# A field and scan kernel: one-hot rows split between two engines, and ScalarE's work regrouped by function table

### What is the reference?

```python
amps = emb[byte_sequence]                                   # gather from 64 rows
onehot = transpose(one_hot(byte_sequence, 64))
h = gelu(conv1d(onehot, w1, b1, pad=3)); h = gelu(conv1d(h, w2, b2, pad=2))
amps = amps * sigmoid(conv1d(h, w3, b3, pad=1))             # the context
lp = locality_shapes[byte_sequence]
center = linspace(0, 1, S) + lp[..., 0] * 0.05
xd = positions[:, None, :] - center[..., None]              # B x S x P
for s in range(4):
    width = abs(lp[..., 1]) * widths[s] + 1e-5; z = xd / width[..., None]
    basis_total += exp(-0.5*z*z) * cos(pi*lp[..., 3] + 2*pi*z) * sigmoid(lp[..., 2]) * scale_weights[s]**2
field = einsum('bsp,bsd->bpd', basis_total, amps)
```

### What was edited?

The constants that the one-hot rows and the centers need move into the first transfer, and the ids and positions of batch 0 come in transfers of their own. ScalarE makes the one-hot rows of batches 0 and 3 by Abs and Relu, VectorE those of 1 and 2. Only four columns of the gathered rows are copied out of PSUM; the amplitudes are multiplied from PSUM in three operations instead of four. ScalarE does three envelopes between the two gelus, and the sines come in blocks of 5, 4, 3 and 4 tiles instead of 3, 3, 3, 3 and 4. The sigmoid of the context is made by Tanh inside the first block of sines instead of Exp, sum and reciprocal. The order on VectorE follows.

```diff
+HOT_ON_ACT = (0, 3)
 TOKEN_ORDER = (
     run("exp_table", 0) + run("square", 0) + run("envelope", 0) + run("square", 1) + run("envelope", 1)
-    + run("square", 2, 3) + run("envelope", 2) + run("amp_exponent", 0) + run("hidden1", 0, 1, 2, 3)
-    + run("wave", 0, 1, 2) + run("hidden2", 0, 1, 2, 3) + run("exp_table", 1) + run("square", 4)
-    + run("envelope", 3) + run("square", 5) + run("envelope", 4) + run("logit_rows", 0) + run("envelope", 5)
-    + run("context", 0) + run("wave", 3, 4, 5) + run("exp_table", 2) + run("envelope", 6, 7, 8)
-    + run("wave", 6, 7, 8) + run("field_out", 0) + run("exp_table", 3) + run("envelope", 9) + run("slot", 1)
-    + run("envelope", 10) + run("slot", 3) + run("envelope", 11) + run("wave", 9, 10, 11) + run("slot", 7, 10, 11)
+    + run("amp_exponent", 0) + run("square", 2) + run("hidden1", 0, 1, 2, 3)
+    + run("exp_table", 1) + run("square", 3) + run("envelope", 2) + run("square", 4) + run("envelope", 3)
+    + run("square", 5) + run("envelope", 4) + run("hidden2", 0, 1, 2, 3)
+    + run("wave", 0, 1) + run("logit_rows", 0) + run("wave", 2, 3) + run("context", 0) + run("wave", 4)
+    + run("exp_table", 2) + run("rates", 0) + run("envelope", 5, 6, 7, 8) + run("field_out", 0) + run("wave", 5, 6, 7, 8)
+    + run("exp_table", 3) + run("envelope", 9) + run("slot", 1) + run("envelope", 10) + run("slot", 3) + run("envelope", 11)
+    + run("wave", 9, 10, 11) + run("slot", 7, 10, 11)
...
+WAVES = (0, 5, 9, 12)
 DVE_ORDER = (
-    run("prepare", 0, 1) + run("constants", 0) + run("prepare", 2, 3, 4, 5) + run("multiply", 0, 1, 2)
-    + run("prepare", 6, 7) + run("amplitudes", 0)
+    run("prepare", 0, 1) + run("constants", 0) + run("prepare", 2, 3, 4, 5) + run("multiply", 0) + run("prepare", 6)
+    + run("multiply", 1) + run("amplitudes", 0) + run("multiply", 2) + run("prepare", 7)
...
-            sp_.dma_start(first, w128[:, 0:FIRST]).then_inc(s_first_in, 16)
+            sp_.dma_start(w128_sb[:, 0:HEAD], w128[:, 0:HEAD]).then_inc(s_first_in, 16)
+            sp_.dma_start(ids_sb[:, 0:1, :], ids[:, 0:1, :]).then_inc(s_ids0_in, 16)
+            sp_.dma_start(ids_sb[:, 1:, :], ids[:, 1:, :]).then_inc(s_ids_in, 16)
+            sp_.dma_start(pos_sb[:, 0:1, :], pos[:, 0:1, :]).then_inc(s_pos0_in, 16)
             sp_.dma_start(const_sb[:, :], const).then_inc(s_const_in, 16)
-            sp_.dma_start(ids_sb[:, :, :], ids).then_inc(s_ids_in, 16)
...
-            for b in range(BATCH):
+            for b in (b for b in range(BATCH) if b not in HOT_ON_ACT):
...
-                last = v_.tensor_copy(loc[:, 6 * k:6 * k + n, :], gathered[k][:, 0:n * (D + 4)].rearrange("p (j e) -> p j e", j=n))
+                last = v_.tensor_copy(loc[:, js, D:D + 4], ps[:, :, D:D + 4])
...
-                link(v_.tensor_scalar(ctx_den[:, :], ctx_exp[:, :], 1.0, None, ALU.add))
-                link(v_.reciprocal(ctx_sig[:, :], ctx_den[:, :]))
+                link(v_.tensor_scalar(ctx_sig[:, :], ctx_tanh[:, :], 0.5, 0.5, ALU.mult, ALU.add))
...
+            for n, b in enumerate(HOT_ON_ACT):
...
+                act(xd[:, n, :], ids_sb[:, b, :], ACT.Abs, bias=w128c("vocab"), scale=-1.0).then_inc(s_away, 1)
+                ac.wait_ge(s_away, n + 1)
+                for i in range(2):
+                    rows = slice(VOCAB * i, VOCAB * i + VOCAB)
+                    act(hot[rows, b, K1 // 2 - i:K1 // 2 - i + SEQ], xd[rows, n, :], ACT.Relu, bias=w128c("unit")[rows, :],
+                        scale=-1.0).then_inc(s_hot_act, 1)
...
-                if j % 3 == 0 and j < TILES - 1:
+                if j in WAVES:
                     nc.scalar.preload_act_table_set("silu_and_others")
...
-                    ACT.Exp, bias=neg_b3[:, :], scale=-1.0).then_inc(s_ctxexp, 1)
+                act(ctx_tanh[:, :].rearrange("p (b t) -> p t b", b=BATCH), ctx_logit[:, 0:TILES].rearrange("p (t b) -> p t b", t=ST),
+                    ACT.Tanh, bias=half_b3[:, :], scale=0.5).then_inc(s_ctxtanh, 1)
```

More of the change, by code:

```diff
@@ L57 @@
 FIRST = PAIRS * HID + D + 4
+HEAD = FIRST + 2 + TILES + 2 * SCALES
+HOT_ON_ACT = (0, 3)
 M = N_DIM // G
@@ L82 @@
 W128, W128_N = columns(
-    [("tok_w1", PAIRS * HID), ("embloc", D + 4), ("tok_w2", K2 * D), ("tok_b1", 1), ("b3", 1), ("widths", SCALES), ("sw", SCALES), ("br", 1),
-     ("ffn_w2", 2 * D), ("ffn_b1", 2), ("w3", K3 * 32), ("b2", 1)]
+    [("tok_w1", PAIRS * HID), ("embloc", D + 4), ("vocab", 1), ("unit", 1), ("place", TILES), ("widths", SCALES), ("sw", SCALES),
+     ("tok_w2", K2 * D), ("tok_b1", 1), ("b3", 1), ("br", 1), ("ffn_w2", 2 * D), ("ffn_b1", 2), ("w3", K3 * 32), ("b2", 1)]
     + [(f"{d}_{n}", k) for d in "fb" for n, k in
@@ L92 @@
 C128, C128_N = columns(
-    [("sel", M * 128), ("ssum", 32), ("tri", 128), ("place", TILES), ("eps", 1), ("one", 1), ("minus", 1), ("mean", D), ("centering", D),
-     ("eye", 128), ("vocab", 1), ("batch", BATCH)])
+    [("sel", M * 128), ("ssum", 32), ("tri", 128), ("eps", 1), ("one", 1), ("minus", 1), ("mean", D), ("centering", D),
+     ("eye", 128), ("batch", BATCH)])
 def make_plan():
@@ L325, in build @@
         scale_w = sb("scale_w", [128, TILES, SCALES])
-        neg_b3 = sb("neg_b3", [128, 1])
-        ctx_exp = sb("ctx_exp", [128, TILES])
-        ctx_den = sb("ctx_den", [128, TILES])
+        half_b3 = sb("half_b3", [128, 1])
+        ctx_tanh = sb("ctx_tanh", [128, TILES])
         ctx_sig = sb("ctx_sig", [128, TILES])
@@ L348, in build @@
         s_w128_in, s_w64_in, s_pos_in = sem("s_w128_in"), sem("s_w64_in"), sem("s_pos_in")
+        s_ids0_in, s_pos0_in = sem("s_ids0_in"), sem("s_pos0_in")
         s_hot = sem("s_hot")
+        s_away = sem("s_away")
+        s_hot_act = sem("s_hot_act")
         s_first = sem("s_first")
@@ L363, in build @@
         s_logit = sem("s_logit")
-        s_negb3 = sem("s_negb3")
-        s_ctxexp = sem("s_ctxexp")
+        s_halfb3 = sem("s_halfb3")
+        s_ctxtanh = sem("s_ctxtanh")
         s_amps = sem("s_amps")
@@ L495, in _ @@
         def _(sp_):
-            sp_.dma_start(first, w128[:, 0:FIRST]).then_inc(s_first_in, 16)
+            sp_.dma_start(w128_sb[:, 0:HEAD], w128[:, 0:HEAD]).then_inc(s_first_in, 16)
+            sp_.dma_start(ids_sb[:, 0:1, :], ids[:, 0:1, :]).then_inc(s_ids0_in, 16)
+            sp_.dma_start(ids_sb[:, 1:, :], ids[:, 1:, :]).then_inc(s_ids_in, 16)
+            sp_.dma_start(pos_sb[:, 0:1, :], pos[:, 0:1, :]).then_inc(s_pos0_in, 16)
             sp_.dma_start(const_sb[:, :], const).then_inc(s_const_in, 16)
-            sp_.dma_start(ids_sb[:, :, :], ids).then_inc(s_ids_in, 16)
-            sp_.dma_start(w128_sb[:, FIRST:], w128[:, FIRST:]).then_inc(s_w128_in, 16)
+            sp_.dma_start(w128_sb[:, HEAD:], w128[:, HEAD:]).then_inc(s_w128_in, 16)
             sp_.dma_start(w64_sb[:, :], w64).then_inc(s_w64_in, 16)
-            sp_.dma_start(pos_sb[:, :, :], pos).then_inc(s_pos_in, 16)
+            sp_.dma_start(pos_sb[:, 1:, :], pos[:, 1:, :]).then_inc(s_pos_in, 16)
             def spread_dt(k):
@@ L574, in _ @@
                 b, t = divmod(j, ST)
-                pe.wait_ge(s_hot, 2 * b + 2)
+                if b in HOT_ON_ACT:
+                    pe.wait_ge(s_hot_act, 2 * HOT_ON_ACT.index(b) + 2)
+                else:
+                    pe.wait_ge(s_hot, 2 * b)
                 for i in range(SPLITS):
@@ L770, in _ @@
                 if t == 0:
-                    pe.wait_ge(s_amps, b + 1)
+                    pe.wait_ge(s_amps, (b * ST + ST - 1) // 6 + 1)
                     if b >= 2:
@@ L831, in _, with gathered_rows @@
             ve.wait_ge(s_ids_in, 16)
-            ve.wait_ge(s_const_in, 16)
             ve.wait_ge(s_pad, 1)
-            for b in range(BATCH):
+            for b in (b for b in range(BATCH) if b not in HOT_ON_ACT):
                 for i in range(2):
                     rows = slice(VOCAB * i, VOCAB * i + VOCAB)
-                    v_.tensor_scalar(hot[rows, b, half - i:half - i + SEQ], ids_sb[rows, b, :], constc("vocab")[rows, :], None,
+                    v_.tensor_scalar(hot[rows, b, half - i:half - i + SEQ], ids_sb[rows, b, :], w128c("vocab")[rows, :], None,
                                      ALU.is_equal).then_inc(s_hot, 1)
+            def gathered_rows(k):
+                n = min(6, TILES - 6 * k)
+                return slice(6 * k, 6 * k + n), gathered[k][:, 0:n * (D + 4)].rearrange("p (j e) -> p j e", j=n)
             for k in range(3):
-                n = min(6, TILES - 6 * k)
-                ve.wait_ge(s_gather, 6 * k + n)
-                last = v_.tensor_copy(loc[:, 6 * k:6 * k + n, :], gathered[k][:, 0:n * (D + 4)].rearrange("p (j e) -> p j e", j=n))
+                js, ps = gathered_rows(k)
+                ve.wait_ge(s_gather, js.stop)
+                last = v_.tensor_copy(loc[:, js, D:D + 4], ps[:, :, D:D + 4])
             link(last)
-            ve.wait_ge(s_w128_in, 16)
             def over_scales(a):
@@ L852, in _ @@
             lshift, lwidth, lamp, lphase = (loc[:, :, D + k] for k in range(4))
```

(59 more changed lines are left out.)

### What did one profiled run look like?

One profiled execution on the slowest core, in us unless ns is written; L12 is line 12 of the kernel. 1 busy time (PEld: TensorE's weight loads), 2 busy tenths in 40 slices (PEclk: granted clock), 3 DMA queues, 4 the chain that ended last, 5 costly groups with the idle time before them and its releaser, 6 DMA issues. The chain is left out here.

```text
span 383.0 us, 3908 instructions
## 1 busy us (share of the span) xinstructions
PE 316.6 (83%) x969; PEld 90.3 (24%) x970; DVE 345.6 (90%) x459; ACT 309.0 (81%) x416; POOL 235.9 (62%) x194
## 2 busy tenths in 40 slices
PE   0959649797999999999899899849896897788774
PEld 0423123222222322222222222102211222213121
DVE  4999999999966999999999999979999986998843
ACT  2499998989999585996996988998977979597540
POOL 6000000004510379799999999999899999899420
PEclk9998958969999999999999999989999999999998
DMA  8300000000056237374274282471471562100000
GB/s 300 107 2 0 0 1 0 0 2 1 0 98 148 59 62 211 81 149 127 57 178 110 59 215 71 100 190 41 80 207 43 130 151 49 43 1 0 14 15 14
DMA packets 16502, 29.83 MB, mean 78 GB/s; under 512 B 3232, under 2 KB 3232, under 8 KB 16224
## 3 DMA queue, kind: packets, MB, share of 16 engines
q1 hardware_dynamic: 16480, 29.58, 31.5%
HBM read 3.88 MB, written 0.52 MB: 12 GB/s over the span
## 5 line engine op out<-in xcount | busy, mean ns | idle before, releaser
L994 DVE TENSOR_TENSOR_SCAN turn<-bank,turn 128x512 f32<-128x512 f32 x128 | 153.1, 1207 | 9.2 <-ACT bank L1234 9.1
L1234 ACT ACTIVATE bank<-xd,neg_A 128x512 f32<-128x512 f32 x112 | 74.6, 682 | 16.5 <-DVE turn L994 15.9
L1350 POOL TENSOR_TENSOR env<-turn,env 128x512 f32<-128x512 f32 x63 | 78.9, 1274 | 6.7 <-DVE turn L994 4.1
L776 PE MATMUL bank<-env,amps 128*64 128x512 f32 x128 | 61.7, 636 | 4.3 <-DVE amps L901 4.1
L1301 POOL TENSOR_TENSOR xn<-hot,first_split 64x512 f32<-64x512 f32 x4 | 8.2, 2062 | 87.5 <-ACT first_split L1124 87.5
L974 DVE TENSOR_TENSOR turn<-bank,amps 128x512 f32<-128x512 f32 x83 | 54.9, 663 | 0.0
L1350 POOL TENSOR_TENSOR turn<-turn,amps 128x512 f32<-128x512 f32 x32 | 40.3, 1270 | 21.4 <-DVE turn L994 19.3
L1088 ACT ACTIVATE env<-xd,neg_half 128x512 f32<-128x512 f32 x64 | 40.7, 710 | 2.5 <-PE bank L776 2.4
L1004 DVE TENSOR_TENSOR env<-env,turn 128x2048 f32<-128x2048 f32 x16 | 36.1, 2283 | 6.9 <-ACT turn L1096 6.9
L1350 POOL TENSOR_TENSOR turn<-turn,env 128x512 f32<-128x512 f32 x32 | 40.1, 1275 | 0.2 <-issue 0.2
L764 PE MATMUL bank<-env,const_sb 128*32 128x512 f32 x128 | 34.2, 613 | 5.0 <-POOL env L1350 4.1
(11 more groups left out here) (196 smaller groups left out, 484.7 us busy)
## 6 DMA issues: line engine op xcount, KB each, us to landing
env<-hid SPq DMA_DIRECT2D x96, 64.0 KB, 2.0
xd<-turn SPq DMA_DIRECT2D x24, 256.0 KB, 4.7
amps<-turn SPq DMA_DIRECT2D x24, 256.0 KB, 4.7
amps<-hid SPq DMA_DIRECT2D x32, 64.0 KB, 2.5
first_rest<-turn SPq DMA_DIRECT2D x8, 256.0 KB, 4.9
ids_sb<-ids SPq DMA_DIRECT2D x1, 1024.0 KB, 6.0
pos_sb<-pos SPq DMA_DIRECT2D x1, 1024.0 KB, 10.3
xd<-first_rest SPq DMA_DIRECT2D x4, 256.0 KB, 4.9
```

Source lines behind the costliest of these rows:

```text
L776: last = mm(field_ps[b % 2][0:D, :], amps[:, j, s, :], env[:, j % RE, s, :], start=t == 0 and s == 0, stop=t == ST - 1 and s == SCALES - 1)
L994: v_.tensor_tensor_scan(state[c % RS], decay[c % RD][:, :], driven, 0.0, ALU.mult, ALU.add).then_inc(s_state, 1)
L1234: act(decay[c % RD][:, :], dt_rep[k % RP], ACT.Exp, scale=neg_A[:, v // BATCH, p:p + 1]).then_inc(s_decay, 1)
L1350: tt(hc[c % RH], state[c % RS], c_rep[k % RW], ALU.mult).then_inc(s_hc, 1)
```

### How long did it take before?

| | |
|---|---|
| median of 3 runs | 385.48 us (383.0 to 387.2) |
| profiled execution, its own time | 384.74 us |
| its span | 383.0 us |
| busy: DVE / PE / ACT / POOL | 345.6 / 316.6 / 309.0 / 235.9 us |
| granted TensorE clock, mean | 0.964 |

### Faster or slower?

Change in run time: +1.3%.

The changed kernel takes 391.02 us (median; 389.87 to 392.36) against 385.51: ratio 1.0129, 95% interval 1.0085 to 1.0173. It is slower by 5.5 us. The profiled execution after has a span of 390.6 us against 383.0: it is the longest of its four (392.36 us), so the traces differ by 7.6 us where the medians differ by 5.5.

What follows compares the result with a forecast made beforehand. ScalarE's last sines were taken to set the scans' start, in the first 127 us. ScalarE's 4.4 us gain was given back, leaving those sines 0.5 us later to 1.5 earlier: 385.0 us predicted, range 381.3 to 388.0.

Steps and rivals of the forecast that it cites:

- The gain at the start: ScalarE's first square was to move from 15.67 us to about 12.6, a gain of 3.1 us.
- the risk named: Tanh or one-hot rows bring further table loads: VectorE loses 4 us more, its slack is gone, kernel takes 390 us.
- The first sine's end: On ScalarE, at about 41.3 us; VectorE's first product starts there instead of at 36.81, after about 7 us idle.
- its lateness behind it: VectorE was to be 4.5 us late with its squared distance, for which ScalarE's ninth envelope waits.
- The field: TensorE's field matmuls were to start at about 53.0 us instead of 54.31; the first took 6.4 us in the trace.
- The ninth envelope: On ScalarE, to wait for VectorE's squared distance until about 67.4 us and end at 70.0 as before.
- ScalarE's last block: The last sines, which set the start of the scans, were to come 0.5 us later to 1.5 earlier.
- The step that failed: VectorE, 4.5 us late, was to stay inside its 6.88 us wait for ScalarE's last sines before the scans.

### Why was the prediction wrong?

The main cause of the measured 5.5 us: five envelopes and both gelus now stand ahead of the first sine, so VectorE's first product starts at 43.77 us instead of 36.81, after 7.67 us of idle time. From there to its product of tile 11 (the twelfth tile) VectorE has no idle time, before or after, and takes the same 72 us (72.1 before, 71.8 after), so that product is 6.66 us late. ScalarE is 2.9 us late too. Both meet in GpSimd's layer-norm product of batch 1: it starts 2.87 us later, for its operand from ScalarE, and takes 3.74 us instead of 1.26, for it now runs into VectorE's late product. TensorE waits for it and then runs part of its work at a lower clock, which is another 1.4 us. So TensorE starts the fields of the last two tiles 6.75 us late, and the twentieth scan is 6.6 us late. With the new orders alone the kernel took 395.84 us (ratio 1.0249); with the other half of the change alone (ids, one-hot rows, amplitudes) 384.41 us (0.9963). With 4 of VectorE's squared distances moved into the idle time, 388.46 us (1.0064): half of the loss went. These delays are from one trace of each kernel, whose spans differ by 7.6 us; 0.9 of them lie behind the last scan and were not explained.

Point by point:

- The gain at the start was forecast at 3.1 us; the first square came 1.63 us earlier (14.04 against 15.67). The ids of batch 0, now a transfer of their own, let ScalarE start its one-hot rows at 5.17 us, where the first rows before started at 7.66. But the ids of the other three batches let both engines go on only at 8.43 us (VectorE waited 1.73 us, ScalarE 1.03). Right in sign, half in size.
- That Abs, Relu and Tanh might bring further table loads was the risk named. None came: ScalarE's timeline has no load between the copy, the Abs and the Relu, or around the Tanh among the sines. By the Trainium skill, "ScalarE: Activation LUTs", section "Table sets: the hidden batching unit", cheap functions such as relu, copy and abs lie in every set; the trace agrees. The forecast had named 390 us for the case that VectorE loses 4 us more by such loads. The measured time lies near that figure by luck, for there were no such loads.
- The first sine's end was forecast at about 41.3 us. VectorE's product could start at 43.77: 1.5 us of the 2.5 by the smaller start gain and 0.7 by the first gelus, which took 3.1 us instead of 2.4, as the fourth waited for the convolution. The mechanism was right, and VectorE's idle time was forecast at 7 us and measured at 7.67, but its lateness behind it was mis-sized: 4.5 us forecast, 6.7 measured.
- The field was forecast to start at 53.0, started at 55.49, and its first tile again took over 6 us (the seventh envelope, released by it, starts at 62.13). The ninth envelope was forecast at 67.4 and started at 69.45. ScalarE's last block was to come between 1.5 us early and 0.5 late, and came 2.86 late (118.91 against 116.05): a term of the sum that was mis-sized. Of that, 1.86 us was there at the ninth envelope (69.45 against 67.59). The rest is a sine that the forecast left out: one sine fewer stands ahead of the seventh envelope, but it stands behind the ninth now, in a block of four instead of three (7.32 us instead of 5.51), and only part of these 1.8 us was made up by shorter waits.
- The step that failed is the last one: "VectorE, 4.5 us late, stays inside its 6.88 us of slack". The 6.88 us were VectorE's wait for ScalarE's last sines, ahead of the product of tile 12. Toward that wait the slack held: VectorE still waited 3.08 us there. But the product ahead of the wait, tile 11's, had no such slack toward GpSimd and TensorE. Before, it ended at 111.18 us, and GpSimd's product of batch 1 ran behind it, from 112.36. After, the two meet and GpSimd ends at 118.97 instead of 113.62; TensorE's projections and tile 11's field stood behind that, and after 3.01 us of idle time TensorE ran four matmuls in 3.48 us instead of 1.99. In eight traces the twentieth scan starts 34.3 to 34.5 us after TensorE starts the last two fields, whenever the first scan comes. That the 6.6 us there are so near VectorE's 6.66 is chance: they are 2.87 by ScalarE's later operand, 2.48 by GpSimd's wait and 1.41 on TensorE, less 0.15.
- Not the main reasons: the place of the projections in TensorE's order, which accounts for some 1.2 us by the traces and 0.2 by the medians (moved behind tile 11's field: 390.79 us, TensorE then waited for VectorE's product itself, until 116.42), and the field's start at the lower clock (TensorE kept busy with 24 useless matmuls: 392.75 us; the seventh envelope came 3.1 us earlier, the ninth 0.2, held by VectorE's squared distances).

Left open: with both the idle matmuls and the squares moved, the first scan was back at its old time (128.97) and the kernel still took 389.41 us. In that trace GpSimd's product started only 0.18 us late, but took 3.50 us, and TensorE lost 1.40 behind it: 3.8 us at the last fields. Yet three of the ten executions of that kernel took 385.6 to 386.2 us, the time of the kernel before, and there is no trace of one of them. A kernel with VectorE's lateness taken away entirely under the new order was not tried, nor one in which GpSimd's product stands clear of VectorE's. Nor was it tried why both halves together cost less than the product of their ratios (1.0129 against 1.0211): in the traces the early ids and one-hot rows bring the twentieth scan forward by 2.0 us under the old order and 2.1 under the new.

### What carries over to other kernels?

An engine's idle time is slack only toward the consumer of what it makes behind that wait. Before spending it, look at each product ahead of the wait and ask which other engine takes it, whether that engine has idle time of its own, and which instruction of a third engine the moved product will now run beside. Grouping work by function table saves 1.28 us a load here, and it puts off the first output that another engine needs: weigh the table load against that engine's idle time (7.67 us). And place a stage's end by the engine that carries its queue into the next stage, not by the first instruction of that stage.

### What did the runs show of the hardware that was not expected?

GpSimd's product of batch 1, with two SBUF operands, takes 1.26 us by itself (before, and with the early ids and one-hot rows alone) and 3.24 to 4.31 us in the six kernels with the new order, where VectorE's product of two SBUF operands falls into it, and then it ends 1.12 to 1.13 us after VectorE's (118.97 against 117.85; 116.50 against 115.37 with the squares ahead; 116.04 against 114.92 with both edits). It waits, it does not share. It goes the other way too: a VectorE subtraction of 0.48 us (128x512) took 1.50 us right behind the product of tile 9, while another product of GpSimd was running (from 104.43 us after the change). The Trainium skill, "SBUF — State Buffer", section "SBUF: two separate sides", says the same: the pair of ports that VectorE and GpSimd share is locked for a whole instruction and "the other fully blocks".

TensorE's granted clock, from the busy time by stretch (busy us of each engine, then granted clock, DMA share, GB/s), after and then before, around the projections of batch 1:

```profile
118.00:124.00 6.00, 4.98 (x8) 1.61 (x9) 3.07 (x2) 5.99 (x4) 0.97 (x1) 0.72 0.94 207
```

```profile
113.00:121.00 8.00, 7.28 (x17) 2.22 (x17) 2.94 (x2) 7.97 (x7) 0.63 (x1) 1.00 0.86 192
```

After 3.01 us of idle time the clock fell from 2.4 GHz to 1.2 for part of the stretch (mean 0.72), and the same four matmuls took 3.48 us instead of 1.99; after 0.52 us of idle time before the change it stayed at full speed. With the squares ahead, 1.96 us of idle time there left them at 1.99 us. So a short wait on TensorE can cost more than its own length. The four projection matmuls and the eight of tile 11's field behind them take 5.64 us together before the change, and 5.64 after the 1.96 us wait with the squares ahead. They take 7.28 us in the changed kernel, and the same 7.28 after 2.76 us of idle time with both edits and after 3.57 us with the new orders alone: 1.64 us on top of the wait itself.
